# Mixture-of-experts kernel: the experts' first projection turned, the second as three products of split operands

### What does this kernel compute?

```python
# x: 4 x 1024 x 512 float32, 16 heads, 16 experts, top 2, W1: 16 x 512 x 256, W2: 16 x 256 x 512
h = layernorm(x) * (1 + ca) + sa
x = x + ga * attention(h, W_qkv, W_o)            # causal, rotary
h = layernorm(x) * (1 + cb) + sb
scores = sigmoid(h @ Wg.T + balance_bias)        # top 2 per token, normalised -> combine
hid = silu(einsum('td,edh->teh', h, W1))
x = x + gb * einsum('teh,te,ehd->td', hid, combine, W2)
```

### What does the change do?

Per slot, VectorE copies the expert's W1 into a two-deep buffer, `w1_now`. TensorE uses that copy as the stationary operand and the turned tokens as the moving one, so that the hidden tile comes out already turned. ScalarE forms SiLU in one instruction. The hidden tile and W2 are each split into a part rounded to fp32r and a remainder in fp32r (the rounded parts on ScalarE, the remainders on VectorE), and the second projection adds three fp32r products per chunk: hi x hi, hi x lo, lo x hi. The turning of the hidden tile and its copy go. The loop is now three slots deep. The buffers of the last stage lie in the space of W1.

```diff
@@ -1211,17 +1211,19 @@
             xg = sb("xg", [P, 4, D])
             idx = sb("idx", [P, 4], i32)
             xg_t = sb("xg_t", [P, 2, C, P])
-            e_neg = sb("e_neg", [P, 2, F])
-            den = sb("den", [P, 2, F])
+            w1_now = sb("w1_now", [P, 2, C, F])
             hid = sb("hid", [P, 2, F])
-            hid_t = sb("hid_t", [P, 2, F // P, P])
+            hid_hi = sb("hid_hi", [P, 2, F // P, P], f32r)
+            hid_lo = sb("hid_lo", [P, 2, F // P, P], f32r)
+            w2_hi = sb("w2_hi", [P, 2, F // P, D], f32r)
+            w2_lo = sb("w2_lo", [P, 2, F // P, D], f32r)
             y_sb = sb("y_sb", [P, 4, D])
 
             idx_ready = sem("idx_ready")
             xg_in = [sem(f"xg_in{k}") for k in range(4)]
             y_out = [sem(f"y_out{k}") for k in range(4)]
-            xt_ps_r, xt_read, up_r, exp_r, den_r, rec_r, hid_r, ht_ps_r, ht_read, y_ps_r, y_read = (
-                sem(n) for n in ("xt_ps_r", "xt_read", "up_r", "exp_r", "den_r", "rec_r", "hid_r", "ht_ps_r", "ht_read",
+            xt_ps_r, xt_read, w1_r, up_r, hid_r, hid_hi_r, hid_lo_r, w2_hi_r, w2_lo_r, y_ps_r, y_read = (
+                sem(n) for n in ("xt_ps_r", "xt_read", "w1_r", "up_r", "hid_r", "hid_hi_r", "hid_lo_r", "w2_hi_r", "w2_lo_r",
                                  "y_ps_r", "y_read"))
 
             with ExitStack() as inner:
@@ -1230,10 +1232,9 @@
 
                 xt_ps = ips("xt_ps", [P, 2, 512])
                 up_ps = ips("up_ps", [P, 2, 512])
-                ht_ps_ = ips("ht_ps_", [P, 2, 512])
                 yo_ps = ips("yo_ps", [P, 2, 512])
 
-                LAST = 3
+                LAST = 2
 
                 def steps(eng, body):
 
@@ -1264,9 +1265,6 @@
 
                     @block.tensor
                     def _(pe):
-                        for k in range(2):
-                            pe.wait_ge(w_in[k], 16)
-
                         def body(s, k, ages):
                             if 0 in ages:
                                 pe.wait_ge(xg_in[k], 4 * (s - k) + 16)
@@ -1277,37 +1275,35 @@
                                                              ident_f[:, :])
                                 mm.then_inc(xt_ps_r, 1)
                             if 1 in ages:
-                                e = pe.value_load(expert_of[0:1, ds(s - 1, 1)], min_val=0, max_val=E - 1)
                                 j = (k + 1) % 2
                                 pe.wait_ge(xt_read, s)
+                                pe.wait_ge(w1_r, s)
                                 if 3 in ages:
                                     pe.wait_ge(hid_r, s - 2)
-                                for c in range(C):
-                                    mm = nc.tensor.matmul(up_ps[:, j, 0:F], xg_t[:, j, c, :],
-                                                          w1_sb[:, ds(e, 1), c, :].squeeze(1),
-                                                          start=(c == 0), stop=(c == C - 1))
+                                for f in range(F // P):
+                                    for c in range(C):
+                                        mm = nc.tensor.matmul(up_ps[:, j, f * P:f * P + P], w1_now[:, j, c, f * P:f * P + P],
+                                                              xg_t[:, j, c, :], start=(c == 0), stop=(c == C - 1))
                                 mm.then_inc(up_r, 1)
                             if 2 in ages:
                                 j = k % 2
-                                pe.wait_ge(hid_r, s - 1)
-                                for c in range(F // P):
-                                    mm = nc.tensor.transpose(ht_ps_[:, j, c * P:c * P + P], hid[:, j, c * P:c * P + P],
-                                                             ident_f[:, :])
-                                mm.then_inc(ht_ps_r, 1)
-                            if 3 in ages:
-                                e = pe.value_load(expert_of[0:1, ds(s - 3, 1)], min_val=0, max_val=E - 1)
-                                j = (k + 1) % 2
-                                pe.wait_ge(ht_read, s - 2)
-                                pe.wait_ge(y_read, PRIMED + s - 4)
-                                for c in range(F // P):
-                                    mm = nc.tensor.matmul(yo_ps[:, j, :], hid_t[:, j, c, :],
-                                                          w2_sb[:, ds(e, 1), c, :].squeeze(1),
-                                                          start=(c == 0), stop=(c == F // P - 1))
+                                pe.wait_ge(hid_lo_r, s - 1)
+                                pe.wait_ge(w2_lo_r, s - 1)
+                                if 3 in ages:
+                                    pe.wait_ge(y_read, PRIMED + s - 3)
+                                products = [(lhs, rhs, c) for c in range(F // P)
+                                            for lhs, rhs in ((hid_hi, w2_hi), (hid_hi, w2_lo), (hid_lo, w2_hi))]
+                                for n, (lhs, rhs, c) in enumerate(products):
+                                    mm = nc.tensor.matmul(yo_ps[:, j, :], lhs[:, j, c, :], rhs[:, j, c, :],
+                                                          start=(n == 0), stop=(n == len(products) - 1))
                                 mm.then_inc(y_ps_r, 1)
                         steps(pe, body)
 
                     @block.scalar
                     def _(act):
+                        nc.scalar.preload_act_table(ACT.Silu)
+                        act.wait_ge(w_in[1], 16)
+
                         def body(s, k, ages):
                             if 0 in ages:
                                 j = k % 2
@@ -1317,43 +1313,47 @@
                                 nc.scalar.copy(xg_t[:, j, :, :].rearrange("p c n -> p (c n)"), xt_ps[:, j, :])\
                                     .then_inc(xt_read, 1)
                             if 1 in ages:
+                                e = act.value_load(expert_of[0:1, ds(s - 1, 1)], min_val=0, max_val=E - 1)
                                 j = (k + 1) % 2
+                                if 3 in ages:
+                                    act.wait_ge(y_ps_r, s - 2)
+                                nc.scalar.copy(w2_hi[:, j, :, :], w2_sb[:, ds(e, 1), :, :].squeeze(1)).then_inc(w2_hi_r, 1)
                                 act.wait_ge(up_r, s)
                                 if 3 in ages:
-                                    act.wait_ge(den_r, s - 2)
-                                nc.scalar.activation(e_neg[:, j, :], up_ps[:, j, 0:F], ACT.Exp, scale=-1.0)\
-                                    .then_inc(exp_r, 1)
-                            if 2 in ages:
-                                j = k % 2
-                                act.wait_ge(ht_ps_r, s - 1)
-                                if 3 in ages:
-                                    act.wait_ge(y_ps_r, PRIMED + s - 4)
-                                nc.scalar.copy(hid_t[:, j, :, :].rearrange("p c n -> p (c n)"), ht_ps_[:, j, 0:F])\
-                                    .then_inc(ht_read, 1)
+                                    act.wait_ge(hid_lo_r, s - 2)
+                                nc.scalar.activation(hid[:, j, :], up_ps[:, j, 0:F], ACT.Silu).then_inc(hid_r, 1)
+                                act.wait_ge(hid_r, s)
+                                nc.scalar.copy(hid_hi[:, j, :, :].rearrange("p c n -> p (c n)"), hid[:, j, :])\
+                                    .then_inc(hid_hi_r, 1)
                         steps(act, body)
 
                     @block.vector
                     def _(dve):
                         dve.sem_inc(y_read, PRIMED)
+                        dve.wait_ge(w_in[0], 16)
 
                         def body(s, k, ages):
+                            if 0 in ages:
+                                e = dve.value_load(expert_of[0:1, ds(s, 1)], min_val=0, max_val=E - 1)
+                                j = k % 2
+                                if 2 in ages:
+                                    dve.wait_ge(up_r, s - 1)
+                                nc.vector.tensor_copy(w1_now[:, j, :, :], w1_sb[:, ds(e, 1), :, :].squeeze(1)).then_inc(w1_r, 1)
                             if 1 in ages:
-
+                                e = dve.value_load(expert_of[0:1, ds(s - 1, 1)], min_val=0, max_val=E - 1)
                                 j = (k + 1) % 2
-                                dve.wait_ge(exp_r, s)
-                                nc.vector.tensor_scalar_add(den[:, j, :], e_neg[:, j, :], 1.0).then_inc(den_r, 1)
-                                dve.wait_ge(den_r, s)
-                                nc.vector.reciprocal(den[:, j, :], den[:, j, :]).then_inc(rec_r, 1)
-                                dve.wait_ge(rec_r, s)
-                                if 3 in ages:
-                                    dve.wait_ge(ht_ps_r, s - 2)
-                                nc.vector.tensor_tensor(hid[:, j, :], den[:, j, :], up_ps[:, j, 0:F], ALU.mult)\
```

(24 more changed lines are left out.)

### What did one profiled run look like?

One profiled execution on the slowest core, in us unless ns is written; L12 is line 12 of the kernel. 1 busy time (PEld: TensorE's weight loads), 2 busy tenths in 40 slices (PEclk: granted clock), 3 DMA queues, 4 the chain that ended last, 5 costly groups with the idle time before them and its releaser, 6 DMA issues. The chain is left out here.

```text
span 1830.2 us, 28070 instructions
## 1 busy us (share of the span) xinstructions
PE 1549.6 (85%) x8660; PEld 1021.0 (56%) x8661; DVE 1350.8 (74%) x2590; ACT 642.1 (35%) x1109; POOL 705.7 (39%) x708
## 2 busy tenths in 40 slices
PE   5479998899999889999988999999738999999700
PEld 0356665556566556666655666654436666666400
DVE  5477779876777977677896776776486777777588
ACT  1114454343454443435543334455101222332100
POOL 3113354442434434245344324445234222222175
PEclk9799999899999989999998999999857999999955
DMA  7644343534334253533434433241292443334399
GB/s 272 222 144 139 121 124 109 148 105 144 92 121 145 81 162 103 169 90 117 152 111 124 150 115 110 87 121 47 87 393 75 127 128 128 128 126 126 107 361 347
DMA packets 133471, 263.53 MB, mean 144 GB/s; under 512 B 15960, under 2 KB 69720, under 8 KB 132336
## 3 DMA queue, kind: packets, MB, share of 16 engines
q1 hardware_dynamic: 112368, 189.76, 32.5%
q0 software_dynamic: 11808, 40.90, 7.2%
q10 hardware_dynamic: 9184, 31.46, 4.3%
HBM read 176.03 MB, written 86.03 MB: 143 GB/s over the span
## 5 line engine op out<-in xcount | busy, mean ns | idle before, releaser
L767 DVE TENSOR_REDUCE neg_max<-ring 128x1 f32<-128x512 f32 (+3 forms) x768 | 404.7, 549 | 49.2 <-PE ring L537 32.5
L664 ACT ACTIVATE probs<-ring 128x1024 f32<-128x1024 f32 (+3 forms) x384 | 310.8, 811 | 235.6 <-PE ring L567 173.3
L532 PE MATMUL ring<-stack_t 96*128 96x512 f32 (+3 forms) x768 | 301.5, 415 | 9.5 <-DVE parts L834 9.5
L509 PE MATMUL ring<-w_parts,h_hi 128*128 128x384 f32 x1024 | 277.4, 352 | 2.1 <-DMA w_parts<-w_dram 1.9
L993 POOL TENSOR_TENSOR rope_a<-rope_a,rope_b 128x256 f32<-128x256 f32 x128 | 127.5, 996 | 392.1 <-DVE rope_b L853 392.1
L562 PE MATMUL ring<-stack_t 128*128 128x512 f32 (+3 forms) x768 | 255.7, 400 | 7.7 <-ACT probs L664 3.4
L978 POOL TENSOR_TENSOR prob_sum<-prob_sum,probs 128x1024 f32<-128x1024 f32 (+3 forms) x128 | 232.6, 1817 | 25.7 <-ACT probs L664 24.5
L532 PEld LDWEIGHTS ring<-stack_t 96*128 96x128 f32 x768 | 147.8, 197 | 154.0 <-issue 66.0
L509 PEld LDWEIGHTS ring<-w_parts,h_hi 128*128 128x128 f32 x1024 | 184.0, 195 | 3.1 <-DVE h_lo L827 3.0
L509 PE MATMUL ring<-w_parts,h_lo 128*128 128x384 f32 x512 | 174.5, 341 | 0.0
L583 PE MATMUL y_ps<-probs,v_tok 128*32 128x512 f32 (+3 forms) x1536 | 168.2, 511 | 2.3 <-ACT probs L664 2.3
(11 more groups left out here) (151 smaller groups left out, 2258.5 us busy)
## 6 DMA issues: line engine op xcount, KB each, us to landing
stack_t<-stack_dram SPq DMA_DIRECT2D x384, 128.0 KB, 3.0
stack_dram<-parts SPq DMA_DIRECT2D x64, 512.0 KB, 2.7
w_parts<-w_dram SPq DMA_DIRECT2D x32, 768.0 KB, 6.5
y_dram<-y_sb SPq DMA_DIRECT2D x80, 256.0 KB, 2.0
x_in<-x SPq DMA_DIRECT2D x32, 256.0 KB, 3.3
x<-x SPq DMA_DIRECT2D x32, 256.0 KB, 3.2
x_dram<-x SPq DMA_DIRECT2D x32, 256.0 KB, 2.9
h_dram<-h SPq DMA_DIRECT2D x32, 256.0 KB, 2.0
```

The costliest lines, as they stand in the source:

```text
L509: mm = nc.tensor.matmul(ring[:, BANK[use], 0:384], lhs[:, c, cols], rhs[:, c, :], start=(k == 0), stop=(k == len(products) - 1))
L532: mm = nc.tensor.matmul(ring[:, BANK[use], 0:width], stack_t[0:MROW, i % 2, 0, h, qt * P:qt * P + P], stack_t[0:MROW, i % 2, 1, h, kc * 51 ...
L664: nc.scalar.activation(probs[:, step % PROBS, :, q0:QC], ring[:, bank:bank + 2, q0:QC], ACT.Exp)\
L767: nc.vector.tensor_reduce(neg_max[:, which, t, h:h + 1], ring[:, BANK[use], 0:width], AX.X, ALU.max, negate=True).then_inc(s_max, 1)
```

### How fast was the old version?

| what | before |
|---|---|
| median of the runs | 1834.26 us |
| the profiled execution: its own time / its span | 1832.07 us / 1830.2 us |
| TensorE matmul busy | 1549.6 us (85%) |
| TensorE weight loads busy | 1021.0 us (56%) |
| VectorE busy | 1350.8 us (74%) |
| ScalarE busy | 642.1 us (35%) |
| GpSimd busy | 705.7 us (39%) |
| in 1400 to 1680 us: PE / VectorE / ScalarE / GpSimd busy | 278.71 / 208.36 / 83.70 / 78.34 us of 280 |
| in 1400 to 1680 us: granted TensorE clock | 1.00 |

### Faster or slower?

Faster: a run takes 2.3% less time than it did.

The changed kernel takes 1792.47 us (median of 4 runs, 1788.8 to 1795.81) against 1837.74 us for the kernel before in runs beside it; the ratio is 0.9768, with a 95% interval of 0.9741 to 0.9796. The profiled execution after took 1794.68 us, its span is 1792.9 us.

What follows compares the result with a forecast made beforehand. The prediction took TensorE to bound the expert loop of 80 tiles; each tile would go from 4.22 to 3.75 us, 80 x (4.22 - 3.75) = 38 us less, giving 1797 us, 8 times in 10 between 1777 and 1832.

Steps and rivals of the forecast that it cites:

- the other engines' share: Expert loop: VectorE at most 3.84 us plus a little handover puts the tile at 3.75 us, above TensorE's sum of 3.54.
- TensorE bounds before, at 4.22 us a slot: Expert loop before the change: TensorE never idle between tile starts at 1410.53 and 1414.75, so 80 x 4.22 = 338 us.
- The second product as six fp32r pieces takes 1.39 us: Second projection: 0.173 us per 384-column fp32r product, scaled to 0.23 for 512 columns, six taking 1.39 us.
- The first product stays at 1.72 us in sixteen pieces: First projection: same columns in twice as many pieces, each 0.107 us like the transposes, about 1.72 us in all.
- VectorE takes 3.1 to 3.84 us, and the slot ends up at 3.75: Expert loop: VectorE 3.84 us at most, about 3.1 with a faster weight copy; tile 3.75 us with a little handover.
- the forecast's own sum for TensorE, 3.54: Expert loop: input transposes 0.43, first projection 1.72 and second 1.39 sum to 3.54 us a tile instead of 4.22.
- Nothing outside the settled slot: Whole kernel: the change acts only in the expert loop, so the gain is 80 x (4.22 - 3.75) = 38 us.
- The other side: sixteen weight loads no longer hide, 1897 us: First projection: sixteen loads in a row take 3.2 us, tile 5.0, kernel about 1897; slower by over 1% had chance 0.14.
- The milder rival: Expert loop: VectorE waiting for ScalarE inside each tile leaves about 4.1 us a tile and 1825 us; no separate chance given.

### Why was the prediction right, and where its terms were off?

The forecast was 38 us less, 1797 us; measured were 1792.47 us, 45 us under the kernel before in the runs beside it (1837.74 us), inside the range. The main cause is the one it named: TensorE's own work sets the time of a slot in the expert loop, and the change takes that work from 4.10 us to 3.61 us, over 80 slots 39 us. With the slow fourth slots (4.21 us, mean of all 4.13) the settled slots give 42 us. The profile shows TensorE's records without a gap in both kernels, and the runs show that the saving comes from TensorE's list part by part. With the one-instruction SiLU alone the kernel took 0.9957 of its time before; with SiLU and the split second product 0.984; with SiLU and the turned first product 0.9914. From the loop's first transpose to the last stage of the profiles these steps take away 5.5 us, then 25.3 us for the split and 13.6 us for the turned product, 44.4 together, and the whole change took 44.0. The first 5.5 us are not TensorE's own work: 2.3 are waits at the two ends of the loop and about 2 the slow slots, which the shorter SiLU ended.

That the forecast came within 5 us is partly luck. Per slot the start was read 0.09 us too long, the first product 0.07 too short and the other engines' share 0.21 too long; over 80 slots that is 7 and 6 us too much gain against 17 us too little.

Point by point:

- *TensorE bounds before, at 4.22 us a slot.* The bound was right, the size 2% too long. The two starts that were read stood around a slow slot; three slots in four take 4.10 us. This added 80 x 0.09 = 7 us to the forecast gain.
- *The second product as six fp32r pieces takes 1.39 us.* It did, 0.23 us each, scaled from shorter products of the attention stage. It had taken 1.72, so this part is worth 0.33 us a slot, the largest.
- *The first product stays at 1.72 us in sixteen pieces.* It took 1.79, 0.111 us a piece. Half as long pieces cost 0.06 us a slot more than the eight long ones (1.73), which takes back a quarter of the 0.22 us that the turning of the hidden tile had cost. This added 80 x 0.07 = 6 us to the forecast gain.
- *VectorE takes 3.1 to 3.84 us, and the slot ends up at 3.75.* This term failed. VectorE's round is 2.69 us: with four of the six products left out of TensorE's list and VectorE's work kept, the slot fell to 2.69 us and the kernel to 1720.3 us. So VectorE had 0.9 us of room in every slot, no handover cost was left to pay, and the slot was TensorE's own sum, 3.61. The term was too long because it added whole records, priced the subtraction by a mean that a few slow rows had raised (1.43 us, where 37 of the 48 rows took 1.21 to 1.23; measured 1.225) and doubled the copy out of PSUM for the weight copy (1.37 us, measured 0.696). It put the slot 0.21 us above the forecast's own sum for TensorE, 3.54, and took 80 x 0.21 = 17 us from the forecast gain.
- *Nothing outside the settled slot.* The shorter SiLU also ended TensorE's waits at the loop's two ends and the slow fourth slots, and alone it took 5.5 us from the loop. The sum had put this at nothing.
- *The other side: sixteen weight loads no longer hide, 1897 us.* They hid: sixteen loads went through in 1.86 us beside the products. The milder rival, VectorE waiting for ScalarE inside each slot, was real as a wait (0.6 to 0.8 us a slot) and cost nothing, as VectorE had the room.

On the failed term: the starts of the 1024-column subtraction and of the next VectorE instruction stand 1.14 us apart, where the record says 1.21 to 1.23. The Trainium skill's "Vector Engine (DVE) Microarchitecture Reference", section 5.2, "Measured stream behaviour on trn2", gives about 1.04 ns per column plus about 75 ns per instruction after queue overlap, measured on integer streams; for 1024 columns that is an estimate of 1.14 us, and the trace agrees.

The one-instruction SiLU is worth little alone, but by an estimate the rest leans on it. VectorE in the kernel before, one slot:

```profile
1504.24 0.29 DVE L1344 TENSOR_SCALAR den<-e_neg 128x256 f32<-128x256 f32 x1 [0.96 <-ACT e_neg L1324]
1504.57 1.75 DVE L1346 RECIPROCAL den<-den 128x256 f32<-128x256 f32 x1
1506.36 0.42 DVE L1350 TENSOR_TENSOR hid<-den,up_ps 128x256 f32<-128x256 f32 x1
1506.69 0.69 DVE L1356 COPY y_sb<-yo_ps 128x512 f32<-128x512 f32 x1
```

Add, reciprocal and multiply hold VectorE 0.33 + 1.79 + 0.33 = 2.45 us from start to start; on top of 2.69 this would be 5.1 us a slot, over TensorE's 3.61. That is an estimate from these rows, and was not tried.

### What carries over to other kernels?

Where one engine is without a gap, price a change by the starts of that engine's instructions, over several rounds of a loop and not one, since a loop unrolled by four may have one slow round in four. For the engine that comes next, count from start to start in a stretch where it is full, not by adding records. A part that takes load off an engine with room gives little by itself; whether it makes room for the part that pays can be estimated from the same starts, but only a run without it would show it.

### What did the runs show of the hardware?

- A plain fp32 product of 128x128 by 512 columns is two records of 0.43 us, one in fp32r of the same size is one of 0.23 us. Three fp32r products (0.69 us) are therefore shorter than one plain product (0.86 us). The Trainium skill's "TensorE: Matmul & The Clock Gate", section "Back-to-back issue gap", gives 518 cycles, 216 ns at full clock, for an isolated product of 512 columns and about 131 ns in a sustained stream; the 0.23 us seen here are near the first and not the second.
- The first product in sixteen pieces of 128 columns, each with a weight load, took 1.79 us, against 1.73 in eight pieces of 256 columns. All weight loads of the changed kernel together are busy 91% of a stretch of the loop (164.61 of 180 us), against 69% before, and no gap opened on TensorE.
- Successive VectorE records overlap by about 0.08 us where the later one waits for nothing; four of them that add up to 2.99 us went round in 2.69. Where it needs the result of the one before, as the reciprocal that of the add, it starts 0.03 us or more after that one's end.
- VectorE's copy of 128x1024 fp32 from SBUF to SBUF took 0.696 us, about as long as its copy of 128x512 out of PSUM (0.684 us).
